# Context projections as seven block products for eight, ahead of both attentions

**Trace summary.** One profiled execution on the slowest core, in us unless ns is written; L12 is line 12 of the kernel. 1 busy time (PEld: TensorE's weight loads), 2 busy tenths in 40 slices (PEclk: granted clock), 3 DMA queues, 4 the chain that ended last, 5 costly groups with the idle time before them and its releaser, 6 DMA issues.

```text
span 1754.5 us, 26813 instructions
## 1 busy us (share of the span) xinstructions
PE 1717.5 (98%) x8736; PEld 1441.9 (82%) x8736; DVE 1024.5 (58%) x1940; ACT 757.4 (43%) x1996; POOL 549.4 (31%) x465
## 2 busy tenths in 40 slices
PE   8999999999999989999999999999999999979998
PEld 6878888888888877788888888888888888858887
DVE  7548777877877857553352534535253352577775
ACT  5544454544544553543442434444243542442221
POOL 4444544544545523422120212212122120122221
PEclk9999999999999999999999999999999999989999
DMA  5111101100110112111110111101011110123231
GB/s 173 49 35 39 40 22 36 42 27 27 42 36 18 49 44 66 29 52 50 40 52 20 57 37 51 51 27 51 25 51 49 39 51 20 28 78 107 97 108 48
DMA packets 51067, 85.92 MB, mean 49 GB/s; under 512 B 6208, under 2 KB 10560, under 8 KB 51008
## 3 DMA queue, kind: packets, MB, share of 16 engines
q1 hardware_dynamic: 50112, 84.96, 15.8%
q10 hardware_dynamic: 896, 0.21, 0.1%
HBM read 83.04 MB, written 2.10 MB: 49 GB/s over the span
## 4 chain that ended last, share of the span: by engine, by line
PE 90%; DVE 6%; issue 2%; ACT 1%; POOL 1%; DMA 0%; SPq 0%; DVEq 0%; ACTq 0%; POOLq 0%
PE bank L276 25%; PE bank L278 25%; PE bank L277 25%; PE bank L303 5%; PE bank L1484 3%; PE bank L1722 3%; PE bank L1665 3%; DVE w_o L266 1%; DVE sm L1134 0%; DVE q_t L1102 0%; DVE x L1112 0%; DMA raw<-l_k_dram 0%; DVE x L1398 0%; DVE v_st L1140 0%; DVE sc L1136 0%
## 5 line engine op out<-in xcount | busy, mean ns | idle before, releaser
L266 POOL TENSOR_TENSOR w_o<-raw,w_o 128x512 fp32r<-128x512 f32 x48 | 62.3, 1297 | 525.6 <-ACT w_o L261 525.6
L276 PE MATMUL bank<-w_o,o_t 128*128 128x512 f32 x512 | 207.7, 406 | 3.2 <-DVE o_t L1337 1.8
L278 PE MATMUL bank<-w_o,o_t 128*128 128x512 f32 x512 | 200.5, 392 | 0.0
L277 PE MATMUL bank<-w_o,o_t 128*128 128x512 f32 x512 | 199.7, 390 | 0.0
L953 ACT ACTIVATE p<-sm,nmx 128x128 f32<-128x128 f32 x256 | 99.8, 391 | 172.1 <-DVE nmx L1324 169.4
L1337 DVE TENSOR_TENSOR o_t<-bank,o_t 128x512 fp32r<-128x512 f32 x64 | 44.2, 691 | 201.2 <-ACT o_t L970 201.2
L1316 DVE TENSOR_TENSOR sm<-bank,b_sb 128x512 f32<-128x512 f32 x64 | 43.9, 685 | 161.9 <-PE bank L1665 161.9
L1358 DVE TENSOR_TENSOR x<-bank,x 128x512 f32<-128x512 f32 x128 | 88.4, 691 | 71.1 <-PE bank L278 69.7
L769 ACT ACTIVATE p_t<-bank 128x512 fp32r<-128x512 f32 x64 | 38.3, 599 | 203.4 <-PE bank L303 203.4
L629 POOL TENSOR_TENSOR q_sq<-q_raw 128x512 f32<-128x512 f32 x64 | 71.5, 1117 | 163.9 <-ACT q_raw L738 163.9
L276 PE MATMUL bank<-wide,xn_t 128*128 (+1 forms) x288 | 119.2, 414 | 0.0
(11 more groups left out here) (206 smaller groups left out, 4572.1 us busy)
## 6 DMA issues: line engine op xcount, KB each, us to landing
raw<-l_q_dram SPq DMA_DIRECT2D x64, 256.0 KB, 2.7
raw<-l_o_dram SPq DMA_DIRECT2D x64, 256.0 KB, 2.6
raw<-l_k_dram SPq DMA_DIRECT2D x40, 256.0 KB, 2.6
raw<-l_v_dram SPq DMA_DIRECT2D x40, 256.0 KB, 2.7
pk<-f_p_dram SPq DMA_DIRECT2D x33, 256.0 KB, 3.5
ps<-f_s_dram SPq DMA_DIRECT2D x33, 256.0 KB, 4.1
raw<-ctx_t_dram SPq DMA_DIRECT2D x12, 256.0 KB, 2.7
x<-x_in_dram SPq DMA_DIRECT2D x8, 256.0 KB, 4.3
```

Source lines behind the costliest of these rows:

```text
L266: eng.tensor_tensor(dst, raw[:, chunks.slot(i), :], dst_high.bitcast(F32), ALU.subtract).then_inc(w_low_p if chunks.pattern[i] == "P" else ...
L276: pe.matmul(dst, lh, rh, start=(first and k == 0), stop=False)
L277: pe.matmul(dst, lh, rl, start=False, stop=False)
L278: last = pe.matmul(dst, ll, rh, start=False, stop=(final and k == n - 1))
```

**Timings so far.**

| | before |
|---|---|
| time, median of 3 runs | 1756.29 us (1754.96 to 1756.82) |
| span of the profiled execution | 1754.5 us |
| TensorE busy | 1717.5 us, 98% |
| VectorE busy | 1024.5 us, 58% |
| ScalarE busy | 757.4 us, 43% |
| GpSimd busy | 549.4 us, 31% |
| TensorE's share of the chain that ended last | 90% |
| HBM read, written | 83.04 MB, 2.10 MB |

**Reference program.**

```python
# x: 8 x 128 x 512, ctx: 8 x 128 x 512, all float32
x = x + L0_xattn(layernorm(x), ctx)   # 32 query heads, 8 key/value heads, head size 128
x = x + L0_ffn(layernorm(x))          # 64 experts of rank 8, the 16 best of each token
x = x + L1_xattn(layernorm(x), ctx)   # RMS norm, 32 heads, position bias, mask, own residual
x = x + L1_ffn(layernorm(x))          # 4-bit weights

# L0_xattn: k = rmsnorm(ctx @ Wk.T), v = ctx @ Wv.T       Wk, Wv: 1024 x 512
# L1_xattn: k = ctx @ w_k.T,         v = ctx @ w_v.T      w_k, w_v: 4096 x 512
```

**Patch.** All ten context projections run first. Each is cut into 2 x 2 blocks of 512 tokens by 256 inputs by 512 columns, and seven block products (steps) of four units (one PSUM bank of 128 x 512 each) replace eight, with sums of blocks ahead of and behind the products. The results go to DRAM. The first layer's keys are normed during passes 1 to 3. Both attentions load keys and values of a head back from DRAM. The second attention computes the scores of the next head, and two pieces of the output projection of the pair of heads before, between the steps of a head. The third layer norm takes the RMS factor from the variance.

```diff
-    kv_c = Chunks(None, "PDPD" "DD" + "P" * 14)
-    q0_c = Chunks(kv_c, "PDPD")
+    q0_c = Chunks(None, "PDPD")
...
+    SU = [(l0_k, 0, "tok"), (l0_v, 0, "tok")] + [(l1_k, 2 * i, "head") for i in range(4)] + [(l1_v, 2 * i, "tok") for i in range(4)]
+    SU_BANKS = (1, 3, 6, 7)
...
 (GpSimd)
+            def operand_low(g):
+                pool.wait_ge(op_high, g + 1)
+                s = g % STEPS
+                pool.tensor_tensor(wop[:, g % RING, 1], raw_block(W_OPERAND[s]), wop[:, g % RING, 0].bitcast(F32), ALU.subtract).then_inc(op_low, 1)
...
 (ScalarE)
+            def operand_high(g):
+                n, s = g // STEPS, g % STEPS
+                if g >= RING:
+                    act.wait_ge(su_mm, UNITS * (g - RING + 1))
+                operand_ready(act, n, s)
+                act.activation(wop[:, g % RING, 0], raw_block(W_OPERAND[s]), ACT.Copy).then_inc(op_high, 1)
...
 (VectorE)
+            def unit(n, s, u):
+                dve.wait_ge(su_mm, UNITS * (STEPS * n + s) + u + 1)
+                acc, p, q = bank[:, SU_BANKS[u], :], p1t[:, u, :], qt[:, u, :]
...
+                if s in (2, 3):
+                    dve.tensor_tensor(q if s == 2 else p, acc, p if s == 2 else q, ALU.add).then_inc(su_dve, 1)
+                    return
...
+                dve.tensor_tensor(dst, acc, q if s == 6 else p, ALU.add).then_inc(su_dve, 1)
+                if s == 5:
+                    dve.tensor_tensor(q, acc, q, ALU.add).then_inc(su_dve, 1)
...
+            for n in range(SUS):
+                for s in range(STEPS):
+                    for u in range(UNITS):
+                        if s >= 1:
+                            unit(n, s, u)
+                        hook(n, 4 * s + u)
...
+                    if n + 1 < SUS and s >= 5:
+                        weight_sum(n + 1, 2 * (s - 5))
+                        weight_sum(n + 1, 2 * (s - 5) + 1)
...
 (TensorE)
+            def unit(n, s, u):
+                g = STEPS * n + s
+                if u == 0:
+                    pe.wait_ge(op_low, g + 1)
+                    if n == 0:
+                        pe.wait_ge(ctx_low, s + 1)
+                if s == 0 and n >= 1:
+                    pe.wait_ge(su_dve, summed(n - 1, 6, u))
+                if s == 1:
+                    pe.wait_ge(su_act, UNITS * n + u + 1)
+                if s >= 2:
+                    pe.wait_ge(su_dve, summed(n, s - 1, u))
...
+                product(pe, bank[:, SU_BANKS[u], :], terms).then_inc(su_mm, 1)
...
-            def values0(k):
...
-            wait_lows(pe, f0_c, 0, F0_K, F0_K)
-            k0(1)
             zt(0)
             zt(1)
-            pe.wait_ge(z_out, NB)
-            values0(0)
...
+                    if more:
+                        scores(i + j, 1 - j, 0)
+                    p_transposes(0)
+                    outs(0)
+                    if more:
+                        scores(i + j, 1 - j, 1)
...
+                    values(0)
+                    if not late:
+                        queries(i + 1, j, 0)
+                    p_transposes(1)
+                    outs(1)
...
+                    values(1)
+                    if not late:
+                        queries(i + 1, j, 1)
```

More of the change, by code:

```diff
@@ L30 @@
 RAW = 4
+SUS = 10
+STEPS = 7
+UNITS = 4
+RING = 3
+STG = 8
 class Chunks:
@@ new lines, in two_layer_block, with at @@
+    v1_d = nc.dram_tensor("v1_d", (H, P, NB, P), F32).ap()
+    SU = [(l0_k, 0, "tok"), (l0_v, 0, "tok")] + [(l1_k, 2 * i, "head") for i in range(4)] + [(l1_v, 2 * i, "tok") for i in range(4)]
+    SU_BANKS = (1, 3, 6, 7)
+    with ExitStack() as top:
+        base = -(-nc.sbuf_base // 64) * 64
+        arena = top.enter_context(nc.sbuf_tensor("arena", [P, nc.sbuf_bytes_remaining // 4 - 32], F32))
+        end = base + arena.shape[1] * 4
+        def at(name, shape, offset, dt=F32):
+            size = 1
+            for n in shape[1:]:
+                size *= n
+            size *= 1 if dt == U8 else 4
+            assert offset % 32 == 0 and offset + size <= end - base, (name, offset + size, end - base)
+            return nc.alloc_sbuf_tensor_at(name, shape, dt, offset=base + offset)
@@ L88, in sem @@
         def sem(name):
             return top.enter_context(nc.semaphore(name))
[L92 to L100, removed]
@@ L113, in two_layer_block @@
[L113 to L136, removed]
@@ new lines, in two_layer_block, with tiny @@
+        m = 68 * KB
+        ident = at("ident", [P, P], m)
+        m0 = at("m0", [P, P], m + 512)
+        m1u = at("m1u", [P, NB, P], m + 1 * KB, U8)
+        b_sb = at("b_sb", [P, 2, P], m + 2 * KB)
+        xn = at("xn", [P, 2, D], m + 3 * KB)
+        keys = at("keys", [RD, NE], m + 7 * KB)
+        st = at("st", [P, NB, 6], m + 7 * KB + 256)
+        mv = at("mv", [P, NB, 2], m + 7 * KB + 448)
+        sc0 = at("sc0", [P, 8, GH], m + 7 * KB + 512)
+        small = m + 7 * KB + 640
+        def tiny(k, name, n, dt=F32):
+            return at(name, [P, n], small + 32 * k, dt)
@@ new lines, in two_layer_block, with k0_tile, k0_turn, su_row @@
+        CTX_SRC = (x[:, 0:2, :], x[:, 2:4, :], stg[:, 2:4, :], stg[:, 0:2, :], x[:, 6:8, :], x[:, 4:6, :], stg[:, 4:6, :])
+        def k0_tile(i):
+            return (0, i) if i < 8 else (1, i - 4) if i < 12 else (1, i - 12)
+        def k0_turn(n, slot, stage):
+            t = 28 * (n - 1) + slot - stage
+            return t // 5 if 1 <= n <= 3 and t >= 0 and t % 5 == 0 and t // 5 < 16 else None
+        def su_row(n, m_, t, u):
+            w, c0, kind = SU[n]
+            if kind == "head":
+                return k1_d[4 * (c0 + m_) + u, :, t * HALF:(t + 1) * HALF], None
+            dst = v0_d if n == 1 else v1_d
+            g = 4 * (c0 + m_)
+            return dst[g:g + 4, :, 4 * t + u, :].rearrange("h p n -> p h n"), "heads"
@@ L516, in groups, with pairs @@
             body(GROUPS - 1, False, True)
+        def pairs(eng, body):
+            body(0, 0)
+            with eng.Fori(1, H // 4 - 1) as k:
+                body(2 * k - 1, 1)
+                body(2 * k, 0)
+            for i in range(H // 2 - 3, H // 2):
+                body(i, i % 2)
         def tiles(eng, body):
@@ L551, in group @@
                         load(sp, chunks, t, i, src)
-            groups(sp, group)
-            for i in range(f0_c.n):
-                load(sp, f0_c, 0, i, f0_src(i))
-                if i == F0_K:
+                    if b == 1 and not last:
+                        k_src, v_src = row(k0_d, g + 1), row3(v0_d, g + 1)
+                        sp.wait_ge(s_mm, NB * g + 1)
+                        sp.dma_start(kr[:, 1 - par, :], k_src).then_inc(kr_loaded, 16)
+                        sp.wait_ge(v_staged, NB * g + 1)
+                        sp.dma_start(vr[:, 1 - par], v_src).then_inc(vr_loaded, 16)
@@ new lines, in _ @@
+            group(0, 0, False)
+            with sp.Fori(1, GROUPS // 2) as k:
+                group(2 * k - 1, 1, False)
+                group(2 * k, 0, False)
+            group(GROUPS - 1, 1, True)
+            for i in range(F0_B):
+                load(sp, f0_c, 0, i, f0_src(i))
+            for k in range(STG):
+                sp.wait_ge(staged[k], 32 * (SUS - 1))
+            for h in range(2):
+                sp.dma_start(k_t1[:, h, :], k1_d[h]).then_inc(k1_loaded[h], 16)
+                sp.dma_start(v1[:, h], v1_d[h]).then_inc(v1_loaded[h], 16)
+                sp.dma_start(b_sb[:, h, :], bias[h]).then_inc(bias_loaded[h], 16)
@@ new lines, in pair @@
+            def pair(i, par):
+                for j in range(2):
+                    n = 2 * i + j
+                    late = isinstance(i, int) and i == H // 2 - 1
+                    for chunks, t, k, what in l1_items(i, j):
+                        src = row(l1_q, n + 3) if what == "q" else row(l1_o, n)
+                        load(sp, chunks, t, k, src)
+                    if not late:
+                        k_src, b_src, v_src = row(k1_d, n + 2), row(bias, n + 2), row3(v1_d, n + 2)
+                        sp.wait_ge(s1_mm, 2 * n + 2)
+                        sp.dma_start(k_t1[:, j, :], k_src).then_inc(k1_loaded[j], 16)
@@ new lines, in _, with hook @@
+            operand_high(0)
+            context_high(1)
+            operand_high(1)
+            for dst, src in ((m0[:, :], mask0), (qn_w[:, :], q_norm), (kn_w[:, :], k_norm), (m1u[:, :, :], mask1),
+                             (shl[:, :], shift_l), (shr[:, :], shift_r), (keys[:, :], f0_keys)):
+                act.dma_start(dst, src).then_inc(small_loaded, 16)
+            def hook(n, slot):
+                i = k0_turn(n, slot, 0)
+                if i is not None:
+                    if i >= 2:
+                        act.wait_ge(k_sum, i - 1)
+                    if i in (0, 4):
+                        act.wait_ge(su_dve, summed(0, 1, 3) if i == 0 else SUMS)
+                    act.activation(k_sq[:, i % 2, :], k_raw[:, i, :], ACT.Square).then_inc(k_squared, 1)
+                i = k0_turn(n, slot, 6)
```

(246 more changed lines are left out.)

1245 lines of the change are left out of this document (538 added, 707 removed).

**Predicted.** The prediction took TensorE to bound the kernel. Its terms summed to -54 + 46 = -8 us; it set the likeliest time at 1743 us, since the projection-phase cost might overlap fully, with a range of 1720 to 1772 us.

**After the run.** Slower: a run takes 0.52% more time than it did.

The changed kernel takes 1765.45 us (median of 4 runs, 1764.76 to 1765.99) against 1755.99 us beside it: 1.0052 of the time before, 95% interval 1.0041 to 1.0064. It is slower by about 9.5 us.

The account below looks back on a forecast made before the run.

Parts of the forecast that it names:

- the cost of the passes: Projection phase: VectorE's bank emptying (19 us) and sums (about 6 us) per 38 us pass, plus key norms, add 10 us.
- The saving: Context projections: seven block products for eight leave 1680 of 1920 wide products, saving 240 x 0.227 = 54 us.
- the start: First projections: doubled blocks, GpSimd's rounding remainders and VectorE's sums before it first empties a bank add 12 us.
- The work taken from the expert stage and the third layer norm: Ten filler product sets (27 us) leave this stretch, so other chains there show: 15 us added.
- The second attention: Heads of the second attention: 7 us of waits added, with VectorE work of 10 us per head.
- the end: End of the kernel: 2 us added.
- the forecast of about 13 us: Second-layer heads: a head falls to about 13 us of TensorE, with 10 us of VectorE work.
- The way to slower that was named: Every projection pass: VectorE falls behind 3 to 4 us as its sums collide with GpSimd's, about 1775 us; slower's chance 0.30.

**Why the prediction was wrong.**

It said 1743 us with a chance of 0.62 for faster; the kernel takes 1765.45 us, inside the range of 1720 to 1772 us but on the other side of the 1755.99 us before. Its terms came to 8 us less, and the point was set lower still because the cost of the passes might overlap fully.

**The main cause.** The 54.5 us that 240 fewer matmuls save are more than lost in places where TensorE stands waiting, or runs at its lower clock behind a wait: 40.5 us in the ten projections (passes) at the start and 19.2 us in the expert stage and the layer norm behind it. What tips the balance is the order of work in the projections: with the first pass's sums on VectorE put behind the emptying of the banks, and the key transposes three units later, the same work took 1748.13 us instead of 1765.45 us.

**The saving (forecast 54 us): right, and on the path.** With the eighth product put back as a repeat of the first the kernel took 1807.72 us, 42 us more, and passes without key norms grew by the full 5.4 us.

**The cost of the passes (forecast 10 us beside 12 us for the start, and perhaps nothing, since VectorE's work might overlap): this step failed.** Start and passes together cost 40.5 us. The start was about right: the first pass's 168 matmuls were issued at 63.4 us, and the kernel before had issued as many wide ones at 53.2 us, with 40 small transposes (about 4 us) between them, which makes the start some 14 us, an estimate. Its cause had been named too, sums that VectorE makes before it first empties a bank: TensorE waited 7.0 us before the third of the seven block products for them, and ordering them by need alone gave 1754.29 us.

The other 26 us or so fell to the passes behind the first. The forecast counted busy time, 19 us of emptying and 6 us of sums on VectorE in a pass of 38 us, and named the key norms without a wait for them. What it did not follow is where each engine stands in program order. In passes 1 to 3 TensorE waited 8.4 us in front of key tiles not yet scaled; moving the transposes alone gave 1757.97 us. An ordinary pass lost 1.5 to 1.6 us, most of it a wait of up to 1.3 us until VectorE had emptied a bank of the pass before, and the pass with the first layer norm's transposes about 7 us, with a wait of 2.2 us for ScalarE's normed tile and the clock at 0.96.

With both orders changed, the first attention starts at 433.7 us instead of 450.4 us, so runs explain 16.7 of the 40.5 us. The other 24 us were read from the trace alone: 3.1 us of them are the later first matmul (9.6 us against 6.5 us), some 6 us the four ordinary passes, about 7 us the pass with the layer norm; the rest stays open.

**The work taken from the expert stage and the third layer norm (forecast 15 us): right in kind, a little small, 19.2 us.** The stretch lost 27.2 us of TensorE work and became 8.0 us shorter. With the same amount of dummy work put back the kernel took 1774.44 us, only 9.0 us more (10.6 us in this stretch of its trace), so 1 to 3 us of the 19.2 us have another cause, which stays open. The clock belongs to it: 0.97 before, 0.88 after, 0.96 with the dummy work.

**The second attention (forecast 7 us of waits) and the end (forecast 2 us): 10.2 us and -5.9 us, 4.3 us together.** The second attention lost 1416 projection matmuls, and 36 wide and 20 small ones moved from it behind its last score; at 0.227 us and about 0.1 us these are 331.6 us, and it became 321.4 us shorter. That 1416 x 0.227 us gives the same 321.4 us is chance. TensorE waited 4.6 us in its first 33.5 us, at a clock of 0.95, and then hardly at all; the rest of the 10.2 us was not taken apart. A head takes 14.8 us (474.2 us for 32 heads); the forecast of about 13 us was low, since a head took 24.9 us before (795.6 us for 32) and lost 48 matmuls, 10.9 us. The moved work came back in part, as it filled time in which TensorE had idled before the first gate product.

**The way to slower that was named** (VectorE's sums collide with GpSimd's in every pass, 3 to 4 us each, 1775 us): not so in every pass, since ordinary passes lose 1.6 us. In the first pass and the key passes the trace shows VectorE's operations stretched beside GpSimd (3.35 us for 1.2 us, 2.85 us for 0.69 us), but no run took the collision away, so its share of the loss is not shown.

**What to carry to other kernels.**

A saving in the bounding engine's work counts only where that engine stays fed: price the first round and the rounds with extra work separately from the steady one, by walking each engine's program order, since an average of busy shares hides a wait that is only order. When two traces are cut at the same event, count the instructions on both sides of the cut: work that a new order moves across it looks like a loss or a gain (here 56 matmuls, some 10 us). When work moves out of a stretch that other engines' chains set, it is filler, and only what exceeds their idle time comes back. Before a restructured kernel is given up, the waits in its first round are worth a look: here ordering alone was worth 17.3 us.

**What the hardware showed that was not expected.**

A VectorE operation that reads both operands from SBUF took up to 4 times as long beside GpSimd (2.85 for 0.69 us; another 3.41 for 1.22 us). The lines of the changed kernel for the weight sums and the scaling of keys (durations in ns: least, median, most):

```profile
L1140 DVE TENSOR_TENSOR raw<-raw x40: 1210/1225/3408, 15.1 to 408.6; 128x1024 f32<-128x1024 f32 x40
...
L1212 DVE TENSOR_TENSOR k_raw<-k_raw,sc x16: 679/692/2848, 71.0 to 192.3; 128x512 f32<-128x512 f32 x16
```

The first pass's timeline of GpSimd:

```profile
20.40 5.78 POOL L667 TENSOR_TENSOR wop<-raw,wop 128x1024 fp32r<-128x1024 f32 x2 [7.59 <-ACT wop L783]
```

The weight sum that began at 23.91 us ended at 27.26 us, 1.08 us after GpSimd's two operations ended at 26.18 us; alone such a sum takes 1.2 us. It looks as if it had waited for GpSimd and then run. The scaling that took 2.85 us began 0.06 us behind a GpSimd operation and ended 0.55 us after it; the other way round, a GpSimd operation that began 0.17 us behind a VectorE sum (at 28.49 us) took 3.28 us for a median of 2.40 us. The Trainium skill, "SBUF — State Buffer", section "SBUF: two separate sides", says that a VectorE operation with two SBUF inputs and a GpSimd operation that reads SBUF share a port pair as an exclusive lock, so that the later one blocks. The trace agrees: 3.35 us against 1.2 us. Operations that read one operand from PSUM did not stretch (L1160: 688 ns in the mean, 692 at most). In the scaling of keys the stretch, 2.85 for 0.69 us, lay right before the transposes that TensorE waited for.
